# Routed experts on 128-row tiles with the tokens stationary and the weights moving

### Which function is being tuned?

```python
probs = jax.nn.softmax(mla_out @ router_w + router_b, axis=-1)
topw, topi = jax.lax.top_k(probs, 2)
topw = topw / (topw.sum(-1, keepdims=True) + 1e-08)
combine = jnp.sum(jax.nn.one_hot(topi, E) * topw[..., None], axis=-2)
h1 = jnp.einsum('bsd,edf->ebsf', mla_out, w1) + b1[:, None, None, :]   # w1: 8 x 512 x 1024
h1 = jax.nn.gelu(h1, approximate=False)
h2 = jnp.einsum('ebsf,efd->ebsd', h1, w2) + b2[:, None, None, :]       # w2: 8 x 1024 x 512
moe_out = jnp.einsum('bse,ebsd->bsd', combine, h2)
return hs + 0.3 * moe_out
```

### What does the change do?

The tiles have 128 rows, and there are 32 of them. The rows are the stationary side in both products, and 512 columns of weights move at a time, so a tile has 48 matmuls with 512 columns (24 for each product). The biases of the first product are added by VectorE, and the hidden rows, which now lie with tokens on partitions, are turned by eight TensorE transposes into the stationary form. The raw weights of an expert are loaded once, into a ring of two experts, the first two ahead of the expert stage. High and low parts are made for every tile from the ring, in eight pieces of 128x1024 (0 to 3 of the first weight, 4 to 7 of the second). ScalarE and VectorE split six of them, and GpSimd makes both parts of pieces 3 and 7 by itself, between the indirect DMAs. The counters `USED_NTH`, `POOL_NTH`, `HIGH_NTH` and `LOW_NTH` give the place of a piece in the order of its engine. The diff, cut to its core; `hidden(t, h)` uses pieces 2h and 2h+1, `result(t)` pieces 4 to 7:

```diff
-TR = 256
-TW = TR // P
+TR = P
 NT = (TOP * B * S + E * (TR - 1)) // TR
 NTE = -(-B * S // TR)
-W1_ORDER = (*range(0, FC, 2), *range(1, FC, 2))
+HALF = FF // 2
+UNITS = 2 * KC + FC
+PIECES = UNITS // 2
+POOL_PIECES = (3, 7)
+XS = 4
+ITEMS = 6
 LIST = B * S + TR + 64
-CLEARS = 12
+CLEARS = 14
...
+def raw_units(k):
+    first = 4 * (k % 2) + k // 2 if k < KC else 2 * k
+    return first, first + (3 if k < KC else 2), 2 if k < KC else 1
...
+def pool_order():
+    first, last = POOL_PIECES
+    order = [(0, first), (0, last), (1, first)]
+    for t in range(NT):
+        order += [k for k in ((t + 1, last), (t + 2, first)) if k[0] < NT]
+    return order
+def use_order():
+    order = [(0, k) for k in range(KC)]
+    for t in range(NT):
+        order += [(t + 1, k) for k in range(KC) if t + 1 < NT] + [(t, k) for k in range(KC, PIECES)]
+    return order
...
+            def split(t, k, slot):
+                if t > 0:
+                    pool.wait_ge(used, USED_NTH[t - 1, k])
+                pool.tensor_copy(part_of(w1h, w2h, k), raw_of(slot, k)).then_inc(pool_high, 1)
+                pool.wait_ge(pool_high, POOL_NTH[t, k])
+                pool.tensor_tensor(part_of(w1l, w2l, k), raw_of(slot, k), part_of(w1h, w2h, k).bitcast(F32),
+                                   ALU.subtract).then_inc(pool_low, 1)
+            pool.wait_ge(plan_done, 1)
+            pool.wait_ge(raw_ready[0], 1)
+            pool.wait_ge(raw_ready[1], 1)
+            pool.wait_ge(mla_ps, B)
             pool.wait_ge(base_stored, 32)
+            for k in POOL_PIECES:
+                split(0, k, 0)
+            need = need_of(pool, 1)
+            pool.wait_ge(raw_ready[0], need)
+            split(1, POOL_PIECES[0], slot_of(need))
             for t in range(NT):
-                for w in range(TW):
-                    pool.wait_ge(y_weighted, TW * t + w + 3)
-                    if t + w > 0:
-                        pool.wait_ge(added[1 - w], (t + w) * 16)
-                    pool.indirect_dma_start(total[:, :], bass.IndirectOffsetOnAxis(ap=row_i[t % 2][:, w, :], axis=0),
-                                            y_t[w][:, :], None, compute_op=ALU.add).then_inc(added[w], 16)
+                if t + 1 < NT:
+                    pool.wait_ge(raw_ready[1], need)
+                    split(t + 1, POOL_PIECES[1], slot_of(need))
+                pool.wait_ge(row_ready, t + 1)
+                pool.wait_ge(y_weighted, t + 1)
+                if t > 0:
+                    pool.wait_ge(added, t * 16)
+                pool.indirect_dma_start(total[:, :], bass.IndirectOffsetOnAxis(ap=row_i[t % 2][:, :], axis=0),
+                                        y_t[t % 2][:, :], None, compute_op=ALU.add).then_inc(added, 16)
+                if t + 2 < NT:
+                    need = need_of(pool, t + 2)
+                    pool.wait_ge(raw_ready[0], need)
+                    split(t + 2, POOL_PIECES[0], slot_of(need))
...
+            def split_high(t, k, slot):
+                if t > 0:
+                    act.wait_ge(used, USED_NTH[t - 1, k])
+                act.activation(part_of(w1h, w2h, k), raw_of(slot, k), ACT.Copy).then_inc(high_done, 1)
...
+            for t in range(NT):
+                if t > 0:
+                    split_high(t, 6, slot_of(before_need))
+                    weigh(t - 1)
+                if t + 3 < NT:
+                    load_rows(t + 3)
+                for h in range(2):
+                    high_hidden(t, h)
+                if t + 2 < NT:
+                    high_rows(t + 2)
+                    following = need_of(act, t + 2)
+                if t + 1 < NT:
+                    gelu(t + 1, 0)
+                if t + 2 < NT:
+                    act.wait_ge(raw_ready[0], following)
+                    split_high(t + 2, 0, slot_of(following))
+                    split_high(t + 2, 1, slot_of(following))
+                if t + 1 < NT:
+                    gelu(t + 1, 1)
+                if t + 2 < NT:
+                    split_high(t + 2, 2, slot_of(following))
+                if t + 1 < NT:
+                    act.wait_ge(raw_ready[1], need)
+                    split_high(t + 1, 4, slot_of(need))
+                    split_high(t + 1, 5, slot_of(need))
+                before_need, need = need, following
+            weigh(NT - 1)
...
+            def piece_ready(t, k):
+                if k in POOL_PIECES:
+                    pe.wait_ge(pool_high, POOL_NTH[t, k])
+                    pe.wait_ge(pool_low, POOL_NTH[t, k])
+                else:
+                    pe.wait_ge(high_done, HIGH_NTH[t, k])
+                    pe.wait_ge(low_done, LOW_NTH[t, k])
+            def hidden(t, h):
+                if h == 0:
+                    pe.wait_ge(xTh_done, t + 1)
+                    pe.wait_ge(xTl_done, t + 1)
+                if t > 0:
+                    pe.wait_ge(biased, 2 * t - 1 + h)
+                for c in range(KC):
+                    if c % 2 == 0:
+                        piece_ready(t, 2 * h + c // 2)
+                    wh, wl = (w[:, c, h * HALF:(h + 1) * HALF] for w in (w1h, w1l))
+                    nc.tensor.matmul(bank[h][:, :], xTl[t % 2][:, c, :], wh, start=(c == 0), stop=False)
+                    nc.tensor.matmul(bank[h][:, :], xTh[t % 2][:, c, :], wl, start=False, stop=False)
+                    m = nc.tensor.matmul(bank[h][:, :], xTh[t % 2][:, c, :], wh, start=False, stop=(c == KC - 1))
+                    if c % 2 == 1:
+                        m.then_inc(used, 1)
+            def hidden_transposes(t):
+                for h in range(2):
+                    pe.wait_ge(gelu_done, 2 * t + h + 1)
+                    if t > 0:
+                        pe.wait_ge(h1Tl_done, 2 * t - 1 + h)
+                    for f in range(4):
+                        m = nc.tensor.transpose(bank[2 + h][:, f * P:(f + 1) * P],
+                                                h1[t % 2][:, (4 * h + f) * P:(4 * h + f + 1) * P], ident[:, :])
+                    m.then_inc(hT_ps, 1)
+            def result(t):
+                if t >= 2:
+                    pe.wait_ge(y_sb, t - 1)
+                for f in range(FC):
+                    if f % 4 == 0:
+                        pe.wait_ge(h1Th_done, 2 * t + f // 4 + 1)
+                        pe.wait_ge(h1Tl_done, 2 * t + f // 4 + 1)
+                    if f % 2 == 0:
+                        piece_ready(t, KC + f // 2)
+                    wh, wl = w2h[:, f, :], w2l[:, f, :]
+                    nc.tensor.matmul(bank[4 + t % 2][:, :], h1Tl[:, f, :], wh, start=(f == 0), stop=False)
+                    nc.tensor.matmul(bank[4 + t % 2][:, :], h1Th[:, f, :], wl, start=False, stop=False)
+                    m = nc.tensor.matmul(bank[4 + t % 2][:, :], h1Th[:, f, :], wh, start=False, stop=(f == FC - 1))
+                    if f % 2 == 1:
+                        m.then_inc(used, 1)
             rows_of(0)
-            def tile(t, p, more):
-                pe.wait_ge(mTh_done, TW * (t + 1))
-                pe.wait_ge(mTl_done, TW * (t + 1))
-                for f in range(FC):
-                    if f % (FC // 2) == 0:
-                        pe.wait_ge(w1h_done, FC * t + f + FC // 2)
-                        pe.wait_ge(w1l_done, FC * t + f + FC // 2)
-                    pe.wait_ge(gelu_done, t * FC + f + 1)
-                    for c in range(KC):
-                        wh, wl = (w[:, c, f * P:(f + 1) * P] for w in (w1h, w1l))
-                        nc.tensor.matmul(bank[f % 2][:, 0:TR], wl, mTh[p][:, c, :], start=(c == 0), stop=False)
-                        nc.tensor.matmul(bank[f % 2][:, 0:TR], wh, mTl[p][:, c, :], start=False, stop=False)
-                        m = nc.tensor.matmul(bank[f % 2][:, 0:TR], wh, mTh[p][:, c, :], start=False,
-                                             stop=(c == KC - 1))
-                    m.then_inc(h_ps, 1)
-                if more:
-                    rows_of(t + 1)
-                for w in range(TW):
-                    pe.wait_ge(y_sb, TW * t + w + 1)
-                    for f in range(FC):
-                        if w == 0:
-                            pe.wait_ge(h1l_done, t * FC + f + 3)
-                            pe.wait_ge(w2l_done, t * FC + f + 2)
-                        hh, hl = (h[:, f, w * P:(w + 1) * P] for h in (h1h, h1l))
-                        nc.tensor.matmul(bank[4 + w][:, :], hl, w2h[:, f, :], start=(f == 0), stop=False)
-                        nc.tensor.matmul(bank[4 + w][:, :], hh, w2l[:, f, :], start=False, stop=False)
-                        m = nc.tensor.matmul(bank[4 + w][:, :], hh, w2h[:, f, :], start=False, stop=(f == FC - 1))
-                    m.then_inc(o_ps, 1)
-            over_tiles(pe, tile)
+            rows_of(1)
+            for h in range(2):
+                hidden(0, h)
+            for t in range(NT):
+                if t + 1 < NT:
+                    hidden(t + 1, 0)
+                hidden_transposes(t)
+                if t + 2 < NT:
```

(235 more changed lines are left out.)

240 lines of the change are left out of this document (79 added, 161 removed).

### What did one profiled run look like?

The page is one execution under the profiler, slowest core; times in us unless marked ns, Lnnn a source line. Parts: engine busy times, 40 slices in busy tenths (PEclk is TensorE's granted clock), DMA queues, the critical chain, the costliest instruction groups (busy, mean ns, idle before and its releaser), DMA issues.

```text
span 1221.6 us, 21010 instructions
## 1 busy us (share of the span) xinstructions
PE 1102.6 (90%) x6788; PEld 903.8 (74%) x6788; DVE 887.0 (73%) x2068; ACT 548.3 (45%) x1068; POOL 262.2 (21%) x219
## 2 busy tenths in 40 slices
PE   3599999986999989999999938999999999999993
PEld 3466666654666667777887728999998998998993
DVE  3555555536999977878877738887888888888881
ACT  1244444335666613333323316564565565556550
POOL 1160000004666620222222220111111111111111
PEclk9899999997999999999999958999999999999997
DMA  7542233218992000000012448878868868778854
GB/s 205 143 149 97 97 97 97 97 49 267 382 382 81 0 12 9 24 25 27 27 27 55 117 132 268 248 215 245 261 199 253 252 205 262 230 227 244 241 144 124
DMA packets 124079, 189.77 MB, mean 155 GB/s; under 512 B 35032, under 2 KB 36284, under 8 KB 123976
## 3 DMA queue, kind: packets, MB, share of 16 engines
q1 hardware_dynamic: 113544, 170.09, 42.0%
q0 software_dynamic: 10496, 19.18, 8.2%
HBM read 137.02 MB, written 55.49 MB: 158 GB/s over the span
## 4 chain that ended last, share of the span: by engine, by line
PE 65%; DVE 14%; SPq 5%; DMA 5%; issue 5%; ACT 3%; POOL 1%; DVEq 1%; ACTq 0%; POOLq 0%
PE bank L998 7%; PE bank L1191 6%; PE bank L1192 6%; PE bank L1193 6%; PE bank L1207 6%; PE bank L1209 6%; PE bank L1208 6%; PE bank L1083 4%; DMA ctx<-in_ctx_dram 4%; PE bank L1157 3%; DVE Wel L1393 3%; PE bank L1099 2%; PE bank L1060 2%; SPq L473 2%; PE bank L1051 2%
## 5 line engine op out<-in xcount | busy, mean ns | idle before, releaser
L1191 PE MATMUL bank<-mTh,w1l 128*128 128x256 f32 x640 | 181.8, 284 | 4.7 <-DVE w1l L1599 4.7
L1192 PE MATMUL bank<-mTl,w1h 128*128 128x256 f32 x640 | 181.8, 284 | 0.0
L1193 PE MATMUL bank<-mTh,w1h 128*128 128x256 f32 x640 | 181.7, 284 | 0.0
L709 POOL DMA_INDIRECT total<-y_t,row_i x40 | 66.4, 1659 | 418.8 <-DVE y_t L1626 402.2
L682 POOL TENSOR_TENSOR We<-We,W_hc 128x512 f32<-128x512 f32 x64 | 100.1, 1594 | 243.3 <-ACT We L795 243.3
L900 ACT ACTIVATE w2h<-raw 128x512 fp32r<-128x512 f32 x160 | 99.6, 623 | 109.8 <-PE bank L1209 108.1
L1191 PEld LDWEIGHTS bank<-mTh,w1l 128*128 128x128 f32 x640 | 123.6, 193 | 5.8 <-issue 5.1
L1207 PE MATMUL bank<-w2h,h1l 128*128 128x512 f32 x320 | 126.4, 395 | 0.0
L1209 PE MATMUL bank<-w2h,h1h 128*128 128x512 f32 x320 | 124.7, 390 | 0.0
L1208 PE MATMUL bank<-w2l,h1h 128*128 128x512 f32 x320 | 124.5, 389 | 0.0
L1192 PEld LDWEIGHTS bank<-mTl,w1h 128*128 128x128 f32 x640 | 123.5, 193 | 0.7
(11 more groups left out here) (207 smaller groups left out, 2355.5 us busy)
## 6 DMA issues: line engine op xcount, KB each, us to landing
raw<-in_L_ffn_w_dram SPq DMA_DIRECT2D x40, 1024.0 KB, 8.1
raw<-in_L_ffn_w_dram SPq DMA_DIRECT2D x20, 2048.0 KB, 9.2
lists<-zeros SPq DMA_DIRECT2D x12, 2560.0 KB, 21.6
ctx<-in_ctx_dram SPq DMA_DIRECT2D x16, 768.0 KB
xs<-lists SPq DMA_DIRECT2D x20, 512.0 KB, 8.2
ctx<-in_ctx_dram SPq DMA_DIRECT2D x16, 512.0 KB
b_t<-in_L_ffn_b_dram SPq DMA_DIRECT2D x20, 256.0 KB, 8.1
x_all<-in_x_dram SPq DMA_DIRECT2D x4, 800.0 KB
```

What stands on the lines that cost most here:

```text
L1191: nc.tensor.matmul(bank[f % 2][:, 0:TR], wl, mTh[p][:, c, :], start=(c == 0), stop=False)
L1192: nc.tensor.matmul(bank[f % 2][:, 0:TR], wh, mTl[p][:, c, :], start=False, stop=False)
L1193: m = nc.tensor.matmul(bank[f % 2][:, 0:TR], wh, mTh[p][:, c, :], start=False, stop=(c == KC - 1))
```

### How long did it take before?

| what | value |
|---|---|
| median of 3 runs | 1226.27 us (1225.3 to 1227.27) |
| profiled execution, its own time | 1223.26 us |
| its span | 1221.6 us |
| TensorE (PE) matmuls, busy | 1102.6 us, 90% |
| VectorE (DVE), busy | 887.0 us, 73% |
| ScalarE (ACT), busy | 548.3 us, 45% |
| GpSimd (POOL), busy | 262.2 us, 21% |
| mean granted TensorE clock | 0.962 |
| moved by DMA | 189.77 MB |

### What was expected?

The prediction took a GpSimd-TensorE loop of 17.2 us a tile as the bound: first result near 752 us, 30 loops 516, last result about 8, tail 24.6, span to median 4.7, giving 1305 us, range 1255 to 1350.

### What happened to the run time?

Slower: a run takes 16.4% more time than it did.

The kernel became slower: 1428.26 us as the median of four runs (1423.15 to 1429.34), beside 1225.8 us for the kernel before (four runs). The ratio is 1.164, with a 95% interval of 1.1619 to 1.166. The profiled execution has a span of 1425.9 us against 1221.6 us. DMA moved 134.28 MB instead of 189.77 MB, so the loads did become fewer.

What follows compares the result with a forecast made beforehand.

Steps and rivals of the forecast that it cites:

- the one forecast: Expert stage: GpSimd's order of piece 7, indirect DMA and piece 3 closes a loop with TensorE, 17.2 us a tile.
- 11.4 us for VectorE: VectorE in a tile of the change: 18 blocks of 512 columns, about 11.4 us, fitting under TensorE's 12.3 us.
- TensorE's need of 12.3 us a tile: TensorE in a tile: 48 matmuls and twelve transposes, 11.0 + 1.3 = 12.3 us; 32 tiles would take 394 us.
- the first result: Start of the expert stage: first tile starts about as before, its result ends near 752 us.
- 17.2 us a tile: GpSimd-TensorE loop: 2 x 3.95 + 1.66 + 6.9 and about 0.8, with TensorE idle for almost 5 us.
- two pieces on GpSimd: Loop term: splits of pieces 7 and 3, 3.95 us each, taken from 3.9 to 4.4 us.
- indirect DMA: Loop term: GpSimd's indirect DMA between piece 7 and piece 3, 1.66 us.
- 30 matmuls behind piece 3: Loop term on TensorE: six matmuls and the 24 of the result behind piece 3, 6.9 us.
- waits, register load: Loop term: waits and a register load, about 0.8 us a tile.
- a clock falling in the idle time: TensorE's idle time in the loop: a falling clock would add to the forecast time; no size given.
- the disturbance: GpSimd's pieces: slower GpSimd work beside a busy VectorE would add to the forecast time; no size given.
- The case for faster: GpSimd piece costs hardly more than half-size block, 1.9 us; loop 12.3 to 13 us, kernel near 1170 us; chance 0.12.

### Why was the prediction right in direction and wrong in size?

**The main cause was the one forecast.** GpSimd makes the high and low parts of two of a tile's eight weight pieces, 3 and 7, and it issues the DMA that adds the result. The change is slower because GpSimd, in its program order, splits piece 7 of the next tile, issues the indirect DMA and only then splits piece 3 of the tile after. Piece 7 can't start before the end of a result, and the next result can't start before piece 3. With the order of the two pieces alone exchanged, and all work kept, the kernel took 1295.8 us instead of 1428.26: 132 of the 202 us that the change cost. TensorE's 181 us of waits for piece 3 were gone.

**The rest lies in VectorE, held up by GpSimd.** With the order exchanged, VectorE was busy 14.92 of 14.95 us in a steady tile. With GpSimd's subtractions left out as well (so that two low parts keep old values), the kernel took 1222.18 us, beside 1224.45 us before, and a steady tile took 12.46 us, TensorE busy throughout. The forecast counted 11.4 us for VectorE and took it out of the question; undisturbed it was 11.62 us, beside GpSimd's subtractions 13.4 to 14.9 us. In the changed kernel itself VectorE was not the limit, but it was the next one.

**TensorE's need of 12.3 us a tile was right** (12.46 us measured where nothing else held it up), and still, with the order exchanged and GpSimd's subtractions left out, it brought no gain over before. With 32 tiles of 12.46 us, 399 us, against 461 us before, some 62 us should have been left over. They went into the start and the changes of expert: the first result of that kernel came at 757 us, where the forecast had 752 (the stage before began at 736), and VectorE stood idle 54.3 us for the biases of the next expert. The engine that issues the loads takes the biases in turn with the weights, and after each it waits for the landing. In its program order the biases of an expert stand behind the first weight of the expert after it, another wait in one queue. At the longest, that weight was issued at 789.79 us, the biases 8.0 us later, and VectorE went on at 802.48 us after 17.12 us of waiting:

```profile
DVE h L1772 <- SPq L641: 54.3, 5, 17.1
...
789.79 0.38 SPq L621 DMA_DIRECT2D raw<-in_L_ffn_w_dram  x1
797.81 0.34 SPq L634 DMA_DIRECT2D b_ring<-in_L_ffn_b_dram  x1
...
802.48 0.69 DVE L1772 TENSOR_TENSOR h<-bank,b_ring 128x512 f32<-128x512 f32 x1 [17.12 <-SPq L641]
```

No run isolated that wait or changed its order.

**The steps that failed are sizes of the loop.** From the end of one result through piece 7, the DMA, piece 3 and 30 matmuls to the end of the next, 17.2 us a tile were forecast and 20.47 measured. The terms:

| term of the loop | forecast, us | measured, us |
|---|---|---|
| two pieces on GpSimd | 7.9 | 8.69 |
| indirect DMA | 1.66 | 2.37 |
| 30 matmuls behind piece 3 | 6.9 | 8.88 |
| waits, register load | 0.8 | 0.53 |

The largest miss, 2.0 us, is TensorE's. The forecast charged 0.23 us for each matmul, the price at full clock, and said only that a clock falling in the idle time would add to it; nothing was entered for it. TensorE stands idle 6.1 us in front of piece 3, and behind that the granted clock is 0.53, the lower of its two levels, and a matmul costs 0.43 us, seven times in a row. With 24 matmuls without use put into that idle time the clock was 1.00 over the tile, the 30 matmuls took 7.17 us, the loop 18.84 us and the kernel 1386.35 us instead of 1428.26: 1.7 of the 2.0 us are the clock's, and most of the rest is the first matmul, counted to its end (0.47 us). The first matmuls behind the idle stretch should have been priced at the lower clock from the start. The Trainium skill, page "TensorE: Matmul & The Clock Gate", section "HAM oscillation — how this bites in real kernels", describes such a case, there with a wait for a DMA: a loop that waits once a pass has its array set back to the lower clock on every pass, and is best restructured so that TensorE stays at the higher one. The trace agrees: 0.53 in the stretch behind the wait, 1.00 in the stretch after it.

The second miss is GpSimd's piece, 4.35 us instead of 3.95. A copy took 1.04 us and a subtraction 2.36 us when nothing was in the way, 3.40 us together, less than forecast; but VectorE was subtracting at the same time, and the subtraction then took 3.2 us. So the undisturbed price was overestimated, and for the disturbance, which the forecast named, nothing was entered. The DMA's 2.37 us instead of 1.66 includes about half a microsecond in which the next copy is already counted; that does not explain it, since the DMA also took 2.37 us with nothing close behind it (issued after both pieces), and what lengthens it was not tried.

**From the loop to the kernel.** Thirty loops with 3.27 us more each are 98 us of the 125.6 us by which the span missed the forecast (1425.9 against 1300.3). Waits for biases at three changes of expert lengthen the mean loop to 21.12 us, another 20 us; the last result took 14.7 us instead of 8, and the first came 6 us later; the tail was 5 us shorter than before. The sum of 1305 us took the piece near the lower end of its 3.9 to 4.4 us, the DMA at its mean from before and the matmuls at full clock, and 1350 us at the upper end left 1.5 us a loop for all that could add to it. The errors of the larger terms all went one way: clock and disturbance come from engines that idle or work side by side in the new loop; why the DMA took longer stays open.

**The case for faster** (a piece on GpSimd costing hardly more than half its size, about 1170 us) fell at its condition: the copy took 1.04 us for 1024 elements a partition against 0.62 for 512, the subtraction 2.36 us against 1.31.

### What carries over to other kernels?

When work goes to an idle engine, write down its program order beside the orders of its producers and consumers and look for a loop: from the release of one piece, through everything in front of the next, back to that release. What the loop adds up to is the time of a pass, however idle every engine looks, and exchanging two pieces in one queue can shorten it with all work kept, here by 132 us. Price the first matmuls behind an idle stretch at the lower TensorE clock (here 0.43 us for seven or more of them), and a GpSimd subtraction beside a VectorE one, both from SBUF, as if they took turns.

### What did the runs show of the hardware?

Where VectorE read two inputs from SBUF, it and GpSimd took turns on whole instructions rather than both slowing evenly. VectorE's two subtractions of one tile in the kernel after the change, in order of time from two short windows:

```profile
1020.13 1.59 DVE L1755 TENSOR_TENSOR w2l<-raw,w2h 128x1024 fp32r<-128x1024 f32 x1
...
1021.65 3.40 DVE L1755 TENSOR_TENSOR w2l<-raw,w2h 128x1024 fp32r<-128x1024 f32 x1
```

VectorE's first one began beside GpSimd's copy, which ended at 1020.65 us, and ended 1.07 us behind it. GpSimd's subtraction ran from 1020.73 to 1023.96 us, 3.23 us long: its end is 2.24 us behind the end of VectorE's first one (1021.72), about its undisturbed 2.36 us. VectorE's second subtraction ends 1.09 us behind GpSimd's, about its undisturbed 1.16 us (three in a row took 3.49 us). Each seems to have stood still while the other worked. With the two pieces exchanged, even an instruction on one element a partition was caught: VectorE's maximum of two SBUF operands (L1783) took 0.99 us instead of 0.15 and ended with GpSimd's copy. The addition behind it (L1787), with one of its inputs from PSUM, lay wholly within GpSimd's subtraction and was not touched:

```profile
1001.00 1.50 POOL L767 CAST w2h<-raw 128x1024 fp32r x1 [4.48 <-PE bank L1358]
1002.59 2.37 POOL L769 TENSOR_TENSOR w2l<-raw,w2h 128x1024 fp32r<-128x1024 f32 x1
...
1001.53 0.99 DVE L1783 TENSOR_TENSOR row_f<-item_t,pad_row 128x1 f32<-128x1 f32 x1
...
1002.67 0.69 DVE L1787 TENSOR_TENSOR y_t<-bank,b_ring 128x512 f32<-128x512 f32 x1
```

That addition has a mean of 692 ns there and 692 ns where GpSimd didn't subtract. The Trainium skill, page "SBUF — State Buffer", section "Who interferes with whom", says that a VectorE instruction with two SBUF inputs contends with a GpSimd instruction that reads SBUF, that the port pair which the two share is an exclusive lock, and that one with at most one SBUF input outside the two-port modes does not contend. The trace agrees in all three, with the numbers above.
